# One pipeline over 32 pairs of tiles in the shared experts' last part, and the routed block's next batch ranked inside the current one

**Profiler page.** The page is one execution under the profiler, slowest core; times in us unless marked ns, Lnnn a source line. Parts: engine busy times, 40 slices in busy tenths (PEclk is TensorE's granted clock), DMA queues, the critical chain, the costliest instruction groups (busy, mean ns, idle before and its releaser), DMA issues. The chain is left out here.

```text
span 9663.2 us, 109509 instructions
## 1 busy us (share of the span) xinstructions
PE 7027.6 (73%) x30368; PEld 3886.1 (40%) x30368; DVE 6509.9 (67%) x20186; ACT 2564.0 (27%) x3981; POOL 436.0 (5%) x321
## 2 busy tenths in 40 slices
PE   6999999977788996555526566565565678898596
PEld 1333333234454664333213343333343355565364
DVE  6777777752235666554799999999999468644201
ACT  3555555542112331111111111111110123222121
POOL 0000000000000000000000000000000034200202
PEclk8999999988768997776656566556555789998698
DMA  2222222211300000000000000000000000001123
GB/s 60 28 28 28 28 28 28 28 45 60 123 0 28 0 0 15 0 0 6 0 1 0 2 2 0 2 2 0 1 2 1 22 30 29 9 0 57 59 72 96
DMA packets 154184, 221.16 MB, mean 23 GB/s; under 512 B 41797, under 2 KB 108412, under 8 KB 151686
## 3 DMA queue, kind: packets, MB, share of 16 engines
q1 hardware_dynamic: 147718, 200.16, 8.9%
q0 software_dynamic: 6144, 16.79, 0.6%
HBM read 131.28 MB, written 34.47 MB: 17 GB/s over the span
## 5 line engine op out<-in xcount | busy, mean ns | idle before, releaser
L365 DVE TENSOR_REDUCE la_mx_half<-la_pM 128x1 f32<-128x512 f32 x2048 | 1329.5, 687 | 350.5 <-PE la_pM L568 345.9
L461 ACT ACTIVATE la_pt<-la_pS 128x1024 f32<-128x1024 f32 x1024 | 1024.2, 1025 | 799.8 <-PE la_pS L602 799.5
L568 PE MATMUL la_pM<-la_kS,la_qS 96*128 96x512 bf16 x2048 | 719.3, 390 | 39.9 <-DVE la_mx_half L365 19.9
L602 PE MATMUL la_pS<-la_qS,la_kS 99*128 99x512 bf16 x2048 | 612.1, 380 | 0.7
L616 PE MATMUL la_pO<-la_pt,la_v 128*17 128x512 f32 x4096 | 539.1, 598 | 0.0
L2155 PE MATMUL ds_ps<-ds_qm,ds_past 128*128 128x128 f32 x448 | 129.6, 442 | 518.8 <-issue 502.4
L1858 DVE SCALAR_TENSOR_TENSOR ds_states<-ds_states,ds_shrink,ds_update 128x256 f32<-128x256 f32 x1024 | 490.8, 479 | 0.0
L568 PEld LDWEIGHTS la_pM<-la_kS,la_qS 96*128 96x128 bf16 x2048 | 162.1, 97 | 750.4 <-DVE la_mx_half L365 672.5
L1852 DVE SCALAR_TENSOR_TENSOR ds_update<-ds_ks,ds_vs 128x256 f32 (+1 forms) x1024 | 427.2, 417 | 0.0
L1864 DVE TENSOR_REDUCE ds_peak<-ds_states 128x1 f32<-128x256 f32 x1024 | 422.9, 413 | 0.1
L2072 PE MATMUL ds_ps<-ds_wqkv,ds_xnT 128*128 128x512 f32 (+1 forms) x512 | 322.2, 772 | 30.2 <-ACT ds_xnT L1944 30.2
(11 more groups left out here) (535 smaller groups left out, 14060.2 us busy)
## 6 DMA issues: line engine op xcount, KB each, us to landing
se_eW<-in_eW SPq DMA_DIRECT2D x32, 1024.0 KB, 9.6
se_eWg<-in_eWg SPq DMA_DIRECT2D x16, 1024.0 KB, 11.6
re_w<-in_re_w SPq DMA_DIRECT2D x16, 1024.0 KB, 9.6
la_qS<-la_qp SPq DMA_DIRECT2D x128, 96.0 KB, 2.7
la_kS<-la_kp SPq DMA_DIRECT2D x128, 96.0 KB, 3.1
mw_w<-in_mw_w SPq DMA_DIRECT2D x4, 2304.0 KB, 13.6
x_sb<-in_x SPq DMA_DIRECT2D x8, 1024.0 KB, 12.0
la_qS<-la_qp SPq DMA_DIRECT2D x128, 64.0 KB, 3.1
```

The lines of the kernel that those rows point to most:

```text
L365: dve.tensor_reduce(mx_half[:, w // NPART, w % NPART // 8, w % 8 // 2, w % 2:w % 2 + 1], pM[:, bank, :], AX.X, ALU.max).then_inc(turn_take ...
L461: act.activation(pt[:, u % 4, :, :], pS[:, 2 * pr:2 * pr + 2, :], ACT.Exp).then_inc(p_ready, 1)
L568: pe.matmul(pM[:, bank, :], qS[0:QK_ROWS, place, t * P:(t + 1) * P], kS[0:QK_ROWS, place, half * HALF:(half + 1) * HALF], start=True, stop ...
L602: ins = pe.matmul(pS[:, 2 * pr + jj, :], kS[0:QK_ROWS + 3, place, kt * P:(kt + 1) * P], qS[0:QK_ROWS + 3, place, half * HALF:(half + 1) * ...
```

**Timings so far.**

| what | us |
|---|---|
| median of three runs | 9678.48 |
| the profiled execution, its own time | 9665.0 |
| its span | 9663.2 |
| TensorE busy | 7027.6 (73%) |
| VectorE busy | 6509.9 (67%) |
| ScalarE busy | 2564.0 (27%) |
| last part of stage 2, first to last matmul | 2512.4 to about 2970 |
| TensorE busy in 2570 to 2970 us of it | 359.01 |
| VectorE busy in the same stretch | 133.92 |
| gathers of stage 4, first to last batch | 3822.6 to 4449.9 |
| TensorE busy in 3911 to 4454 us of stage 4 | 274.59 |
| VectorE busy in the same stretch | 294.69 |

**Computes.**

```python
# stage 2 (slot experts); o is (8, 16, 256) after the experts, 16 heads of 16
out = _mha(x, o, o, c_Wq, c_bq, c_Wk, c_bk, c_Wv, c_bv, c_Wo, c_bo)
```

```python
CAP = 128
scores = x @ w_router
_, idx = jax.lax.top_k(scores, CAP)
x_sel = jnp.take_along_axis(x, idx[:, :, None], axis=1)
h = rmsnorm(x_sel, g1)
q, k, v = ...                                  # h @ W_qkv.T, 16 heads of 16
att = softmax(where(mask, -inf, q k^T / sqrt(16)))
x_attn = (att v) @ W_out.T
h2 = rmsnorm(x_sel + x_attn, g2)
x_ff = jax.nn.silu(h2 @ W1.T) * (h2 @ W2.T) @ W3.T
out = x.at[jnp.arange(Bq)[:, None], idx].set(x_sel + x_attn + x_ff)
```

**Change tried.** Stage 2's last part: the loop over batches is unrolled into one sequence of steps over all 32 pairs. A step transposes pair n+3, scores pair n+2, subtracts maxima and exponentiates pair n+1, normalises probabilities and transposes pair n, and makes the output of pair n-1. The folds are in double buffers and each batch's is done in three parts in steps of the batch before, through one PSUM bank; ScalarE copies them instead of VectorE. The x tiles are transposed a pair at a time into a bank of their own.

Stage 4: batch b+1's row of scores is made at the start of batch b, its comparisons are spread over five places in batch b, its selection follows the attention output, and its gather stands between the feed-forward's up matmuls and its transposes. Batch b+2 is normalised and scored near the end of batch b. Rows, gathers and transposed selections share PSUM bank 7.

```diff
+            NPAIR = NT // 2
+            PER = TB // 2
+            XB, SB, PB, OB, FB = 0, 2, 4, 6, 7
+            STEPS = range(-PER - 1, NPAIR + 1)
+
...
+                    for n in STEPS:
+                        if (n + 5) % PER == 0 and (n + 5) // PER < B:
+                            b = (n + 5) // PER
+                            wait(dve, fold_psum, 3 * b)
+                            for c in range(KC):
+                                for dst, src in ((Kbd, khT), (Vbd, vhT)):
+                                    dve.tensor_tensor(dst[:, c, :].rearrange("p (h s) -> p h s", s=NS_), bd[:, :].rearrange("p (h s) -> p h s", s=NS_),
+                                                      src[:, c, b * NS_:(b + 1) * NS_].unsqueeze(1).to_broadcast([P, P // NS_, NS_]), ALU.mult).then_inc(bd_ready, 1)
+                        i, ahead = n % 2, (n + 1) % 2
+                        s4 = ps[:, SB + ahead, :].rearrange("p (g s) -> p g s", s=NS_)
+                        e4, e4_ahead = (e_[:, j, :, :].rearrange("p a (h s) -> p (a h) s", s=NS_) for j in (i, ahead))
+                        if pair(n + 1):
+                            dve.wait_ge(s_psum, n + 2)
+                            dve.tensor_reduce(top[:, ahead, :], s4, AX.X, ALU.max).then_inc(top_ready, 1)
+                        if pair(n):
+                            dve.wait_ge(e_ready, n + 1)
+                            dve.tensor_reduce(total[:, i, :], e4, AX.X, ALU.add).then_inc(total_ready, 1)
+                        if pair(n + 1):
+                            dve.wait_ge(top_ready, n + 2)
+                            wait(dve, pT_psum, n)
+                            dve.tensor_tensor(e4_ahead, s4, top[:, ahead, :].unsqueeze(2).to_broadcast([P, 2 * NH, NS_]), ALU.subtract).then_inc(s_ready, 1)
+                        if pair(n):
+                            dve.wait_ge(total_ready, n + 1)
+                            dve.reciprocal(inv[:, i, :], total[:, i, :]).then_inc(inv_ready, 1)
+                        if pair(n + 4):
+                            normalise(n + 4, 0)
+                        if pair(n):
+                            dve.wait_ge(inv_ready, n + 1)
+                            dve.tensor_tensor(e4, e4, inv[:, i, :].unsqueeze(2).to_broadcast([P, 2 * NH, NS_]), ALU.mult).then_inc(p_ready, 1)
+                        if pair(n + 4):
+                            normalise(n + 4, 1)
+                        if pair(n - 1):
+                            dve.wait_ge(out_psum, n)
+                            xt = k.x[:, 2 * n - 2:2 * n, :]
+                            dve.tensor_tensor(xt, xt, ps[:, OB, :].rearrange("p (a n) -> p a n", a=2), ALU.add).then_inc(x_done, 1)
...
+                    for n in STEPS:
+                        if pair(n + 3):
+                            act.wait_ge(xnT_psum, n + 4)
+                            act.activation(xnT[:, :, (n + 3) % 2 * 2 * P:((n + 3) % 2 + 1) * 2 * P], ps[:, XB + (n + 3) % 2, :].rearrange("p (c q) -> p c q", c=KC),
+                                           ACT.Copy).then_inc(xnT_ready, 1)
+                        b, part = n // PER + 1, n % PER
+                        if part < 3 and 0 <= b < B:
+                            act.wait_ge(fold_psum, 3 * b + part + 1)
+                            if part == 0:
+                                act.activation(rowb[:, b % 2, :], ps[0:1, FB, 0:HSL], ACT.Copy).then_inc(fold_ready, 1)
+                            else:
+                                act.activation((None, WqK, VWo)[part][:, b % 2, :, :], ps[:, FB, :].rearrange("p (c n) -> p c n", c=KC), ACT.Copy).then_inc(fold_ready, 1)
+                        if pair(n + 1):
+                            act.wait_ge(s_ready, n + 2)
+                            act.activation(e_[:, (n + 1) % 2, :, :], e_[:, (n + 1) % 2, :, :], ACT.Exp).then_inc(e_ready, 1)
+                        if pair(n):
+                            act.wait_ge(pT_psum, n + 1)
+                            act.activation(pT[:, n % 2, :, :, :], ps[:, PB + n % 2, :].rearrange("p (a c q) -> p a c q", a=2, c=KC), ACT.Copy).then_inc(pT_ready, 1)
...
+                    for n in STEPS:
+                        if pair(n + 3):
+                            turn(n + 3)
+                        if pair(n + 2):
+                            scores(n + 2)
+                        if n % PER < 3 and 0 <= n // PER + 1 < B:
+                            fold(n // PER + 1, n % PER)
+                        if pair(n):
+                            pe.wait_ge(p_ready, n + 1)
+                            wait(pe, pT_ready, n - 1)
+                                    ins = pe.transpose(ps[:, PB + n % 2, (a * KC + c) * P:(a * KC + c + 1) * P], e_[:, n % 2, a, c * P:(c + 1) * P], k.ident[:, :])
+                        if pair(n - 1):
+                            b = (n - 1) // PER
+                            pe.wait_ge(pT_ready, n)
+                            wait(pe, x_done, n - 1)
+                            if (n - 1) % PER == 0:
+                                pe.wait_ge(fold_ready, 3 * b + 3)
...
+                def normalise(b, link):
...
+                def scores(b, link):
+                    link(dve.tensor_reduce(score[:, :], prod[:, :, :], AX.X, ALU.add))
+                    dve.wait_ge(s["row_psum"], b * NHALF)
...
+                def select(b, link):
...
+                    dve.wait_ge(s["selT_psum"], b * 2)
...
+                    if ahead > 0:
+                        compare(b + 1, range(0, 3), link)
                     dve.wait_ge(s["qkv_psum"], b + 1)
...
+                    if ahead > 0:
+                        compare(b + 1, range(3, 6), link)
                     s4 = ps[:, 0:4, :].rearrange("p a (h q) -> p (a h) q", q=CAP)
...
+                    if ahead > 0:
+                        compare(b + 1, range(6, 7), link)
                     dve.wait_ge(s["e_ready"], b + 1)
...
+                    if ahead > 0:
+                        compare(b + 1, range(7, 8), link)
                     dve.wait_ge(s["o_psum"], b + 1)
...
+                    if ahead > 0:
+                        select(b + 1, link)
                     dve.wait_ge(s["attn_psum"], b + 1)
...
+                    if ahead > 1:
+                        normalise(b + 2, link)
                     dve.wait_ge(s["down_psum"], b + 1)
...
+                    if ahead > 1:
+                        scores(b + 2, link)
 
...
-                scored(0, link)
-                with hinted(dve, 0, B - 1) as b:
-                    batch(b)
-                batch(B - 1, last=True)
+                for b in range(2):
+                    normalise(b, link)
+                    scores(b, link)
+                    if b == 0:
+                        compare(0, range(TB), link)
+                        select(0, link)
+                with hinted(dve, 0, B - 2) as b:
+                    batch(b, 2)
+                batch(B - 2, 1)
+                batch(B - 1, 0)
...
+                def rows(b, first=False):
                     for half in range(NHALF):
                         pe.wait_ge(s["spread_ready"], b * TB + (half + 1) * 4)
-                        pe.matmul(ps[:, half, :], ones[:, :], spread[:, 4 * half:4 * half + 4, :].rearrange("p t q -> p (t q)"),
+                        if half:
+                            pe.wait_ge(s["row_ready"], b * NHALF + 1)
+                        elif not first:
+                            pe.wait_ge(s["xs_taken"], b)
+                        pe.matmul(ps[:, 7, :], ones[:, :], spread[:, 4 * half:4 * half + 4, :].rearrange("p t q -> p (t q)"),
                                   start=True, stop=True).then_inc(s["row_psum"], 1)
+
+                def gather(b):
                     for t in range(TB):
                         pe.wait_ge(s["sel_ready"], b * TB + t + 1)
-                        ins = pe.matmul(ps[:, 2, 0:D], sel[:, t, :], xn[:, t, :], start=(t == 0), stop=(t == TB - 1))
+                        ins = pe.matmul(ps[:, 7, 0:D], sel[:, t, :], xn[:, t, :], start=(t == 0), stop=(t == TB - 1))
                     ins.then_inc(s["xs_psum"], 1)
...
                     ins.then_inc(s["up_psum"], 1)
+                    pe.wait_ge(s["selT_ready"], (b + 1) * 2)
+                    if ahead:
+                        gather(b + 1)
                     pe.wait_ge(s["ff_ready"], (b + 1) * 2)
                     for c, (f, n) in enumerate(FF_CHUNKS):
```

More of the change, by code:

```diff
@@ L1013, in slot_experts, with pair, wait @@
                 "s_psum", "s_ready", "e_ready", "p_ready", "pT_psum", "pT_ready", "out_psum", "x_done"))
-            step = sem("step_c")
-            NPAIR = TB // 2
+            top_ready, total_ready, inv_ready = sem("c_top_ready"), sem("c_total_ready"), sem("c_inv_ready")
+            NPAIR = NT // 2
+            PER = TB // 2
+            XB, SB, PB, OB, FB = 0, 2, 4, 6, 7
+            STEPS = range(-PER - 1, NPAIR + 1)
+            def pair(n):
+                return 0 <= n < NPAIR
+            def wait(eng, signal, n):
```

(125 more changed lines are left out.)

35 lines of the change are left out of this document (12 added, 23 removed).

**After the run.** Change in run time: -2.9%.

The changed kernel takes 9391.65 us (median of four, 9384.01 to 9408.25) against 9678.17 us for the kernel before: ratio 0.9706, 95% interval 0.9685 to 0.9727, that is 286.5 us less. The profiled execution of after spans 9406.4 us, 257 us less than the one of before, and is the longest of its four.

The account below looks back on a forecast made before the run. The prediction took TensorE and its clock to bound the shared experts' last part, and a 24.7 us serial start to burden each routed-block batch. Its sum was 9678 - 115 - 110, about 9455 us, range 9370 to 9605.

Parts of the forecast that it names:

- The two savings add: Shared experts' last part and routed block: both stages run by themselves, so savings of 115 and about 110 us add.
- The routed block: Stage 4: 24.7 us with nothing beside it at each batch's start; net 16 us a batch saved, about 110 us altogether.
- What is given back: Routed block: gather before the ff transposes, about 5 us; next scores and spread before the residual adds, about 4 us.
- The shared experts' last part: Stage 2's last part, bound by TensorE and its clock: about 340 us instead of 455, saving 115 us.
- a pair of tiles at 8.8 us at full clock: Shared experts' last part: four groups of 1.68 us, about 1.3 us of transposes and 0.7 us of folds per pair.
- The clock will be mostly at full: Shared experts' last part: a short start at half clock, then mostly full, giving about 340 us.
- The clock falls after waits of about 1 us or more and rises in the dense run: Shared experts' last part: TensorE's waits lower its clock, each batch's opening transposes and folds raise it; the pipeline removes most waits.
- If the clock stayed at half throughout: Shared experts' last part: about 510 us, 55 us lost; with no routed-block saving 9733 us; chance of ending slower 0.02.

**Why the prediction was right or wrong.**

The change makes the kernel 286.5 us faster, 9678.17 to 9391.65 us; the forecast was 9455 us, with 9370 to 9605 us as the range, so direction and range held, and its sum had 225 us of savings where 286.5 us came. By the two traces its largest part is TensorE's clock in the shared experts' last part: the same 1152 matmul instructions keep TensorE busy for 293 us at a mean granted clock of 0.88 instead of 408 us at 0.66, 115 us less. Close to it comes the routed block with 113 us, where the next batch is ranked in VectorE's waits and TensorE no longer idles for it; the last 37 us are idle time of TensorE in the shared experts' part. What the kernel does after the change in a few words: a batch of the routed block costs 71 us instead of 89, and TensorE does the same matmuls of the shared experts' last part in 293 us of busy time instead of 408.

- **The two savings add.** Right. With the new last part alone the kernel took 9511.88 us, with the new routed block alone 9559.6 us: 164.5 and 116.8 us, 281 us in sum against 286.5 us together.
- **The routed block: 24.7 us of serial start taken off a batch, 5 and 4 us given back, about 10 us lost once at the start, about 110 us in all.** Right: 116.8 us alone and 112.9 us between the two traces. The terms give 15.7 us a batch, which less 10 us is 116 us for eight batches and 100 us for the seven that are ranked ahead; the traces have seven times 17.7 us, less 10.3 us at the start. TensorE's 16.25 us of idleness for the ranking is gone. The gather now lies in the feed-forward, 3.6 us at full clock. What is given back is partly another thing than I named: about 2 us wait for the residual adds, and about 6 us for making the next row in one bank in two halves ahead of the first transposes.
- **The shared experts' last part: about 340 us instead of 455, a saving of 115 us.** This is the term that was mis-sized: 310.9 us and 297.1 us in two traces of the same code, instead of 462.6 us, and 164.5 us between the medians. I had put a pair of tiles at 8.8 us at full clock; it took 8.1 us where the clock never fell, in 200 us of the changed kernel with its last repeated wait taken away (888 matmul instructions, 36 to a pair), which is some 22 us for 32 pairs. The rest of the 340 us, about 58 us, was allowed for a start at half clock and for falls; the two traces have about 52 and 38 us beyond 32 pairs of 8.1 us. How much of it the falls take differs between executions of the same code, and I had no term for that.
- **The clock will be mostly at full.** Right, and the main cause of what this part gained: of the 152 us between its two traces only 37 us are idle time of TensorE, 115 us are the same matmuls at a mean granted clock of 0.88 instead of 0.66.
- **The clock falls after waits of about 1 us or more and rises in the dense run of transposes and folds that opens a batch, so fewer waits keep it up.** The outcome is right, the reason only half, and this step failed as it was put. In the trace of the kernel before, two of the eight batches went through all their waits of 0.69 us at full clock, and four of the six long stretches at half clock began behind two waits of 0.63 to 0.69 us. The changed kernel with its last repeated wait taken away took 9381.92 us. With about 1 us of wait put back into each of its 32 steps (31 us in all) the clock stayed at full and the kernel took 23 us more, 9404.63 us. With the same waits and the x tiles' transposes moved away from between the output matmuls and the next scores the clock was at 0.79 and the kernel at 9498.24 us. With that order and no such waits it was at full, 9385.51 us. So in this layout the clock is lost by the two together: a wait in each pair, and scores straight behind outputs. The loop of before had both, which is why I take them for a part of its loss; that step is argued and not shown, since the old loop was not run with one of them removed. It also had a wait of 1.70 us for folded weights at the head of every batch, and each of the six long stretches at half clock began 2 to 10 us behind one; this rival is untested, as the change took these waits away together with the others. Waits in another place, ahead of the transposes of the probabilities, brought short falls even in the good order: with 14 us more of them the kernel took 39 us longer, 9430.77 us.
- **If the clock stayed at half throughout, it would cost 55 us.** This did not happen, and no run shows it.

What stays open is why the order matters, and which of the waits and the order cost the old loop its clock. In the kernel at 0.79 TensorE was busy for nearly all of long stretches at half clock: idle for 3 us between 2606 and 2684 us.

**What to carry to other kernels.**

Before costing a TensorE-bound stage, compare the granted clock in it with TensorE's idle time: here busy time fell by 115 us for the same instructions, three times what the removed waits were worth. Put the consumer of a copied result a step later, and try another order of the same matmuls: here transposes between the output matmuls and the scores kept the clock at full even with a wait in each step. Try the order and the waits each alone and together, as here each was nearly free by itself (4 and 23 us) and the two cost 116 us. Whether this holds for other mixes of matmuls no run here shows. For work that one engine does at the head of every batch, such as ranking, count that engine's own waits in the batch before: here VectorE's comparisons of eight tiles were spread over four of its waits, and a batch became 18 us shorter.

**What the runs showed of the hardware that was not expected.**

A busy TensorE does not imply the full clock. The windows view of the kernel of 9498.24 us, with about 1 us of wait in each step and the x transposes behind the scores:

```profile
2620.00:2624.00 4.00, 4.00 (x9) 1.88 (x7) 0.78 (x2) 0.00 (x0) 0.00 (x0) 0.50 0.00 0
2624.00:2628.00 4.00, 4.00 (x9) 2.17 (x8) 0.69 (x1) 0.00 (x0) 0.00 (x0) 0.50 0.00 0
2628.00:2632.00 4.00, 4.00 (x10) 2.21 (x10) 0.43 (x1) 0.00 (x0) 0.00 (x0) 0.50 0.00 0
```

TensorE was busy in all 12 us and had 1.2 GHz, and the clock stayed so from about 2606 to 2684 us. With the transposes put between outputs and scores, and waits of the same total length, TensorE was idle for 22 of 200 us and had 2.4 GHz throughout. The Trainium skill, "TensorE: Matmul & The Clock Gate", Part 1, says that the default state is throttled and activity releases the throttle. By recorded busy time alone the traces here do not agree; the measurement decides. What in the order matters was not tried: the kernel that kept the full clock has the same matmuls, those with one-row weights (cbo, rowb) among them.

The same code also took 297.1 and 310.9 us in its last part in two traces, and the old code 462.6 and 491.2 us, since the clock fell in different places; with the remaining wait of 0.71 us a batch moved out of TensorE's way four executions lay within 9 us, where those of the changed kernel spread over 24 us.
